# A cross network on eight cores: six products per block kept in float32 instead of four, and small work placed elsewhere

### Which function is being tuned?

```python
e = jnp.stack([tbl_f[ids[:, f]] for f in range(32)], axis=1)   # 2048 x 32 x 16
x0 = h = e
for i in range(3):                                             # W1, W2: 128 x (32*64)
    z = (x0[:, :, None, :] * h[:, None, :, :]).reshape(B, F * G, E)
    y = relu(jnp.einsum('oc,bce->boe', Ws[i], z) + bs[i][None, :, None])
    x_keep, h = (y[:, :64, :], y[:, 64:, :]) if i < 2 else (y, y)
    xs.append(x_keep)
z = jnp.sum(jnp.concatenate(xs, axis=1), axis=2)
h = jnp.concatenate([z, dense_ctx], axis=1)
y = relu(relu(h @ W_top1 + b_top1) @ W_top2 + b_top2) @ W_top3
```

### What was edited?

Each block has six whole items instead of four, three in each layer, four D items (1, 6, 11, 14) as before (then 2, 6, 11, 14), and six P items instead of eight. The relus of h_turned for layer 2 have places of their own. On VectorE the cut of the squares, both shift products and the sum of y0 and y1 (now of the block before) stand behind item 7. Gathers on GpSimd begin at item 2.

```diff
@@ -65,7 +65,7 @@
 
 
 
-KIND = ["PPDPPFDF" + "FPPDPPDF"] * STEPS
+KIND = ["PDFPFPDF" + "FPPDFPDF"] * STEPS
 ALL = tuple(range(N_ITEMS))
 
 
@@ -88,21 +88,23 @@
 
 PE_LOW_AFTER = {"D": 2, "P": 2}
 
-ACT_LAYER2 = 3
-ACT_SQ = 4
-ACT_X4 = 5
+ACT_LAYER2 = 1
+ACT_SQ = 6
+ACT_X4 = 7
 ACT_LAYER1 = 7
-ACT_H0 = (12, 13)
-ACT_Y0 = 5
-ACT_TURN = (-1, -1, 0, 1)
-ACT_Y1 = 10
-DVE_SQ = 5
-DVE_Z0 = (6, 7)
-DVE_SUM2 = 7
-DVE_SUM01 = 12
+ACT_H0 = (12, 12)
+ACT_Y0 = 6
+ACT_TURN = (-1, 0, 0, 2)
+ACT_TURN1 = (7, 7, 7, 8)
+ACT_Y1 = 11
+DVE_SQ = 7
+DVE_Z0 = (7, 7)
+DVE_SUM2 = 6
+DVE_SUM01 = 7
+DVE_LAST_SUM01 = 14
 SQ_AFTER = 2
 PE_LAYER0 = 7
-GATHER_AT = (4, 5, 5, 6, 7, 7, 8, 8)
+GATHER_AT = (2, 4, 6, 6, 7, 7, 8, 8)
 WARM = 8
 WARM_GAP = 4
 PE_TOP1 = {7: (0, 1), 13: (2,)}
@@ -578,9 +580,11 @@
                 act.wait_ge(z_ready, items_until(n, L1_END))
                 relu(h_same[0:HALF, :], acc1[0:HALF, :], bias_sb[0:HALF, 3:4])
                 relu(h_same[HALF:P, :], acc1[0:HALF, :], bias_sb[0:HALF, 3:4]).then_inc(h1_ready, 1)
-                for q in range(QUADS):
-                    rows = slice(0, QUAD) if q % 2 else slice(QUAD, HALF)
-                    relu(h_turned[q * QUAD:(q + 1) * QUAD, :], acc1[rows, :], bias_sb[rows, 3:4]).then_inc(h1_turned, 1)
+
+            def turn_h1(q):
+
+                rows = slice(0, QUAD) if q % 2 else slice(QUAD, HALF)
+                relu(h_turned[q * QUAD:(q + 1) * QUAD, :], acc1[rows, :], bias_sb[rows, 3:4]).then_inc(h1_turned, 1)
 
             def end_y1(n):
 
@@ -644,8 +648,9 @@
                 for it in ALL:
                     if of_kind(b, it, "DP"):
                         high_part(b, it)
-                    if it in ACT_TURN:
-                        turn_h0(b, ACT_TURN.index(it))
+                    for q, at in enumerate(ACT_TURN):
+                        if it == at:
+                            turn_h0(b, q)
                     if it == ACT_LAYER2 and b:
                         end_layer2(b - 1)
                     if it == ACT_SQ and b + 1 < BLOCKS:
@@ -654,10 +659,14 @@
                         take_x4(b + 1)
                     if it == ACT_LAYER1:
                         end_layer1(b)
+                    for q, at in enumerate(ACT_TURN1):
+                        if it == at:
+                            turn_h1(q)
                     if it == ACT_Y1:
                         end_y1(b)
-                    if it in ACT_H0 and b + 1 < BLOCKS:
-                        end_h0(b + 1, ACT_H0.index(it))
+                    for half, at in enumerate(ACT_H0):
+                        if it == at and b + 1 < BLOCKS:
+                            end_h0(b + 1, half)
                     if it == ACT_Y0:
                         end_y0(b)
             end_layer2(BLOCKS - 1)
@@ -740,6 +749,11 @@
                 dve.tensor_reduce(dst[:, bass.ts(n, ROWS)], src.rearrange("p (b e) -> p b e", e=EMBED),
                                   AX.X, ALU.add).then_inc(done, 1)
 
+            def sum_y01(n):
+                dve.wait_ge(y0_ready, n + 1)
+                dve.wait_ge(y1_ready, n + 1)
+                lane_sum(cin01, n, y01[:, n % 2, :], y01_summed)
+
             def sum_y2(n):
                 dve.wait_ge(y2_ready, n + 1)
                 lane_sum(cin2, n, y2[:, :], y2_summed)
@@ -776,14 +790,15 @@
                         low_part(*made)
                     if it == DVE_SQ and b + 1 < BLOCKS:
                         cut_squares(b + 1)
-                    if it in DVE_Z0 and b + 1 < BLOCKS:
-                        shift_products(b + 1, DVE_Z0.index(it))
+                    for part, at in enumerate(DVE_Z0):
+                        if it == at and b + 1 < BLOCKS:
+                            shift_products(b + 1, part)
                     if it == DVE_SUM2 and b:
                         sum_y2(b - 1)
-                    if it == DVE_SUM01:
-                        dve.wait_ge(y0_ready, b + 1)
-                        dve.wait_ge(y1_ready, b + 1)
-                        lane_sum(cin01, b, y01[:, b % 2, :], y01_summed)
+                    if it == DVE_SUM01 and b:
+                        sum_y01(b - 1)
+                    if it == DVE_LAST_SUM01 and b == STEPS - 1:
+                        sum_y01(b)
             sum_y2(BLOCKS - 1)
 
 
```

### What does the profiler show before the change?

How to read it: one execution, slowest core, us unless ns; L and a number is a source line. 1 busy time by engine, 2 the same in 40 slices (tenths; PEclk the granted TensorE clock), 3 DMA queues, 4 the chain that set the end, 5 groups by cost and what they waited for, 6 DMA issues and landing times.

```text
span 279.1 us, 2780 instructions; the slowest of 8 cores (275.7 to 279.1 us)
## 1 busy us (share of the span) xinstructions
PE 257.4 (92%) x862; PEld 158.3 (57%) x862; DVE 223.0 (80%) x210; ACT 198.1 (71%) x257; POOL 215.7 (77%) x133
## 2 busy tenths in 40 slices
PE   0899498999999999999999999999999999998996
PEld 0343264567546655666466655665567546754674
DVE  0435857998989988998899889988998899958900
ACT  2332954999399948996699849984998499919523
POOL 4875598699889988999899989998899149932900
PEclk9999889999999999999999999999999999999999
DMA  6939279559704960398019920891169720000000
GB/s 140 266 64 220 52 183 204 113 96 264 148 16 105 247 146 7 60 257 188 10 20 232 219 46 16 225 237 32 20 175 221 174 78 0 2 0 1 0 0 2
DMA packets 14113, 31.31 MB, mean 112 GB/s; under 512 B 3377, under 2 KB 9090, under 8 KB 12050
## 3 DMA queue, kind: packets, MB, share of 16 engines
q1 hardware_dynamic: 9266, 27.88, 43.8%
q10 hardware_dynamic: 2784, 2.72, 3.6%
q0 software_dynamic: 2048, 0.53, 2.0%
HBM read 30.36 MB, written 0.75 MB: 111 GB/s over the span
## 4 chain that ended last, share of the span: by engine, by line
DVE 32%; PE 26%; ACT 16%; issue 14%; DMA 6%; POOL 6%; SPq 0%; DVEq 0%
DVE z_cut L727 10%; ACT z_hi L603 8%; DVE psum L727 7%; PE psum L431 6%; PE psum L437 6%; PE psum L448 6%; POOL emb L355 6%; DVE z_lo_D L735 5%; PE psum L438 5%; DVE z L694 5%; DMA emb<-table,index_sb 3%; DVE cin L740 3%; ACT psum L524 2%; DVE zsq_cut L700 2%; DMA x<-x_rows 2%
## 5 line engine op out<-in xcount | busy, mean ns | idle before, releaser
L366 POOL TENSOR_TENSOR z_lo_P<-z_cut,z_hi 128x1024 fp32r<-128x1024 f32 x64 | 152.3, 2407 | 31.0 <-ACT z_hi L603 27.0
L437 PE MATMUL psum<-z_hi,w_hi 128*128 128x512 f32 x192 | 81.7, 425 | 10.9 <-ACT z_hi L603 9.2
L524 ACT ACTIVATE psum<-psum,bias_sb 32x512 f32<-32x512 f32 (+1 forms) x96 | 62.1, 647 | 40.5 <-issue 23.7
L727 DVE TENSOR_TENSOR z_cut<-xrep,psum 128x1024 f32<-128x1024 f32 x64 | 76.3, 1214 | 4.1 <-ACT psum L524 4.1
L438 PE MATMUL psum<-z_hi,w_lo 128*128 128x512 f32 x192 | 76.7, 400 | 0.0
L355 POOL DMA_INDIRECT emb<-table,index_sb x64 | 62.9, 983 | 15.9 <-issue 14.9
L603 ACT ACTIVATE z_hi<-z_cut 128x1024 fp32r<-128x1024 f32 x64 | 66.7, 1055 | 3.0 <-DVE z_cut L727 2.3
L431 PE MATMUL psum<-z_whole,w_full 128*128 128x512 f32 x128 | 60.2, 592 | 0.3 <-DVE z_whole L727 0.3
L437 PEld LDWEIGHTS psum<-z_hi,w_hi 128*128 128x128 f32 x192 | 36.4, 189 | 38.6 <-ACT z_hi L603 24.4
L727 DVE TENSOR_TENSOR z_whole<-xrep,psum 128x1024 f32<-128x1024 f32 x32 | 38.9, 1215 | 14.0 <-issue 8.0
L448 PE MATMUL psum<-z_lo_P,w_hi 128*128 128x512 f32 x128 | 46.4, 443 | 0.0
(11 more groups left out here) (55 smaller groups left out, 115.8 us busy)
## 6 DMA issues: line engine op xcount, KB each, us to landing
xrep<-x_rows SPq DMA_DIRECT2D x64, 256.0 KB
z<-x_rows SPq DMA_DIRECT2D x14, 512.0 KB, 7.3
x<-x_rows SPq DMA_DIRECT2D x7, 256.0 KB, 5.6
xrep<-w_cut ACTq DMA_DIRECT2D x2, 768.0 KB
emb<-table,index_sb POOLq DMA_INDIRECT x64
w_full<-w_whole ACTq DMA_DIRECT2D x1, 512.0 KB
x_rows<-emb SPq DMA_DIRECT2D x8, 64.0 KB, 1.6
wt_sb<-wt SPq DMA_DIRECT2D x2, 256.0 KB, 13.2
```

Of the source, the lines that this page charges most:

```text
L366: pool.tensor_tensor(z_lo["P"][:, slot(b, it, "P", LOW_RING["P"]), :, :], z_cut[:, slot(b, it, "P", CUT_RING), :, :], z_hi[:, slot(b, it, ...
L437: pe.matmul(acc, w_hi[:, w, m, :], z_hi[:, z, m, :], start=(first and m == 0), stop=False)
L524: return act.activation(out_, in_, ACT.Relu, bias=b)
L727: dve.tensor_tensor(z, xrep[:, b % 2, 2 * (p % MATES):2 * (p % MATES) + 2, :], h.unsqueeze(1).broadcast_to([P, 2, TOK]), ALU.mult).then_in ...
```

### What were the times without the change?

| | before |
|---|---|
| median of 3 runs | 282.81 us (281.77 to 307.12) |
| the profiled execution, time | 281.37 us |
| its span on the slowest core | 279.1 us |
| TensorE busy | 257.4 us (92%) |
| VectorE busy | 223.0 us (80%) |
| GpSimd busy | 215.7 us (77%) |
| ScalarE busy | 198.1 us (71%) |
| GpSimd subtraction z_lo_P, mean of 64 | 2407 ns |
| ScalarE copy to z_hi from z_cut, mean of 64 | 1055 ns |
| VectorE product to z_cut, mean of 64 | 1214 ns |

### What was expected?

TensorE was taken to set the pace of a 29.22 us block: floor 28.0 us plus waits of about 0.4 us makes 28.4 us, 0.8 x 7.5 = 6 us less over the run, so 277.0 us, range 273.5 to 281.5 us.

### Faster or slower?

The edit saved 2.9% of the run time.

| | before | after |
|---|---|---|
| median of 5 runs | 282.81 us (280.63 to 307.12) | 273.53 us (272.96 to 275.8) |
| the profiled execution, time; span of its slowest core | 281.37; 279.1 us | 275.8; 273.6 us |
| span of core 0 in it | 275.7 us | 268.3 us |
| TensorE busy, slowest core | 257.4 us | 257.5 us |
| GpSimd busy, slowest core | 215.7 us | 176.7 us |

The ratio after to before is 0.9712, with a 95% interval of 0.9639 to 0.9784: faster by 2.9%. The ratio leaves out the disturbed execution of 307.12 us before and the one of 274.04 us after, in which the cores of one die took 1.5% longer than those of the other at a lower clock.

A forecast was written before the change was run, and what follows sets the result against it.

The forecast's parts named there:

- TensorE sets the pace, and its floor rises to 28.0 us: Repeated block: TensorE's 27.4 us of work grows by 0.64 us, as two cut items become whole, to 28.0 us.
- Waits of 0.4 us would stay: TensorE in each block: waits of about 0.4 us in place of 1.8 us, giving a block of 28.4 us.
- the seven and a half blocks that the forecast counted: Whole run: 0.8 us saved per block over seven and a half blocks, 6 us less.
- The move of the y1 relu behind item 11's copy ends the wait there: Layer 2, item 11: the relu (0.68 us) goes behind the copy (1.03 us), which should end TensorE's 0.53 us wait.
- Two copies fewer on ScalarE and two subtractions fewer on GpSimd, off the path by themselves: Each block: about 2.1 us of copies leave ScalarE and two subtractions leave GpSimd, neither by itself on the path.
- The way to the other side, that 1.8 us of waits stay because the copy of x holds VectorE up ahead of layer 0: Rival: waits stay, 0.64 us comes on top eight times, time about 288 us; no chance of its own given.
- The other moved places: VectorE between items 7 and 8: squares, both shift products and a sum stand there, partly in 1.23 us of idle time.

### Why was the prediction right on the sign, and where it was too small?

The forecast was 277.0 us with a range of 273.5 to 281.5 us, and held a change within 2% for likelier (0.50) than a gain of over 2% (0.44). The measured 273.53 us, 2.9% faster, lies at the very edge of that range.

The main cause of the gain is that each block (29.21 us before, on core 0) is now as long as TensorE's own work, 28.10 us, and TensorE shows no wait in it. Two parts of the change did that. Six whole items in place of four took work from GpSimd and ScalarE, and the y1 relu went behind item 11's copy, for which TensorE had waited. Alone they brought 0.45 and 0.29 us a block, together 1.11 us. Steady block on core 0:

| | y1 relu behind item 10 | y1 relu behind item 11, its sum later |
|---|---|---|
| four whole items, eight subtractions on GpSimd | 29.21 us (before) | 28.92 us |
| six whole items, six subtractions on GpSimd | 28.76 us | 28.10 us |

The lower right kernel, with these two parts alone and every other operation in its old place, took 276.7 us beside 284.37 us for the kernel before (ratio 0.9747, 0.9664 to 0.9831; the whole change: 0.9712, 0.9639 to 0.9784).

**TensorE sets the pace, and its floor rises to 28.0 us: right for the kernel after, not for the one before.** The forecast took 27.4 us of work from the steps of the chain and added 2 x 0.32 us for two items that need 1.72 us as float32 instead of 1.40 us in six products. The block measured 28.10 us, and the steps of 1.72 and 0.23 us stand unchanged in the trace after. In the kernel before, though, TensorE's 27.4 us were 1.8 us short of the block, and GpSimd's 28.9 us stood nearer to it.

**Waits of 0.4 us would stay: this term was mis-sized.** The forecast gave no row for the 0.4 us, and none of it shows in a steady block: the block is 28.10 us and not 28.4, and it gave 1.11 us and not 0.8. Taken over the seven and a half blocks that the forecast counted, the 0.3 us are 2.3 of the 3.5 us by which 277.0 us was too high. The span of core 0 fell by 7.4 us, against 6 us forecast, and the medians of the slowest core by 9.3 us; the other 1.2 us of the miss are not assigned.

**The move of the y1 relu behind item 11's copy ends the wait there: right, and worth more than the idle time shown.** The profile showed 0.53 us of idle time; the relu put back alone into the kernel after lengthened the block by 0.66 us, as long as the relu itself takes (0.69 us), and gave 281.11 us beside 284.17 us for the kernel before. The idle time shown for TensorE is less here than what the wait costs, since a record of 0.39 us moves the chain on by only 0.23 us and so reaches into the wait.

**Two copies fewer on ScalarE and two subtractions fewer on GpSimd, off the path by themselves: wrong.** On GpSimd the busy share of 77% hid that in a block with gathers it had nearly nothing to spare. Eight subtractions and eight gathers take 28.9 us with the gaps between gathers; with the y1 relu and its sum moved and the old kinds kept, the block stopped at 28.92 us, at 280.4 us beside 284.37 us for the kernel before, and GpSimd waited for nobody in it. In the kernel before it had 0.3 us of waiting a block. The whole items matter because they take two 2.4 us subtractions from it: TensorE pays 0.64 us and the limit of 28.9 us goes. On VectorE such a subtraction costs half: 1.22 us here, a ratio of 1.97. The Trainium skill's page "GPSIMD Engine Reference", section "3.1 Elementwise — side-by-side cycle accounting", has 1.96 for a float32 addition of two tensors with N=2048; the trace agrees, with subtractions of 1024 elements a partition.

ScalarE's copies were on the path of the kernel before too: VectorE waited 0.94 us a block for the squares of x, which ScalarE made behind five copies. With the new kinds alone there were three copies ahead of them, that wait was gone, and the block fell to 28.76 us (281.47 us beside 284.17 us). With the y1 relu and its sum moved and the old kinds kept, the wait was still there, 1.2 us. That it was the copies, and not the new order of the items, is how the traces read; it was not tested by itself.

**The way to the other side, that 1.8 us of waits stay because the copy of x holds VectorE up ahead of layer 0: it did not come.** VectorE waits 0.74 us there, as feared, but its idle time ahead of item 8 absorbs it (1.23 us before, 0.19 us after), and TensorE shows no wait from 97 to 211 us.

**The other moved places: the forecast weighed one group of them, on VectorE, and not their order.** With the new kinds and only the y1 relu and its sum moved, a steady block is 28.10 us, so the other moves are no part of the gain in it. They are not harmless by themselves either. With the old kinds all the new places together took 291.4 us, 2.6% more than before; there the y2 relu behind item 1 waited 1.49 us for TensorE ahead of the last relu of h_turned, and VectorE stood still for 2.91 us a block until that relu came. With the squares and shift products put back alone into the kernel after, a block took 28.58 us: VectorE then had the squares, a shift product and the sum of y2 ahead of item 7's product, for which TensorE waited. Both causes are read from the timelines, and no run puts only one of these operations elsewhere.

### What carries over to other kernels?

Sum every engine's work over one steady block, gaps between its instructions included, and compare all the sums with the block: here TensorE (27.4), VectorE (27.0) and GpSimd (28.9) all lay within 2.3 us of 29.21 us, and taking the waits of one only leads to the next. A little more work on TensorE was a good trade here because it lifted a limit on GpSimd that stood above TensorE's own. The y1 relu belonged behind the copy that TensorE waits for. The new places as a whole were harmless with one string of kinds and cost 2.6% with another, so an order of small operations should be tried again when the sequence of work changes.

### What did the hardware show that was not expected?

GpSimd's time between two indirect gathers is not free time. Each gather that follows another is 0.95 us of busy time with 0.30 us idle ahead of it, in which GpSimd waits for nothing that the profile shows, so eight cost nearly 10 us a block (28.92 us less eight subtractions of 2.4 us), and its busy time was 26.63 us in a block of 28.92 us that it filled. The Trainium skill's page "Perfetto Trace Analysis", section "Identifying the Most-Contended Engine", takes GpSimd's occupancy as a fair measure; here it stood at 92% with nothing left, and the measurement decides.

A wait at the start costs more than itself on one core. In the profiled execution after, core 5 is the slowest (273.6 us, core 0: 268.3 us), and it started its first whole item at 38.0 us, core 0 at 32.2 us. Its windows at the start (length, then busy time and instructions of TensorE, of its weight loads, of VectorE, ScalarE and GpSimd, granted clock, DMA share, GB/s):

```profile
20.50:27.40 6.90, 2.81 (x5) 0.53 (x3) 2.12 (x4) 0.69 (x1) 2.22 (x3) 0.69 1.00 200
27.40:34.20 6.80, 6.80 (x13) 3.00 (x13) 3.87 (x4) 2.65 (x4) 0.00 (x0) 0.81 0.26 71
34.20:41.00 6.80, 5.26 (x19) 3.31 (x19) 6.68 (x7) 4.88 (x7) 5.55 (x3) 1.00 0.99 263
```

TensorE waited 3.96 us for a product z of layer 0 that VectorE makes, in the first of these stretches, and the granted clock was 0.69 and then 0.81 of its full 2.4 GHz in these two stretches, a mix of its two levels, before it was 1.00 again. Right behind the wait four records of layer 0 took 4.27 us; on core 0, which had no such wait and a clock of 1.00 throughout, six took 3.00 us. So core 5 lost more than the 3.96 us, though other waits at the start differ between these two cores as well, and this is one execution. What VectorE itself waited for there (4.40 us, outside the core by the profile) is left open.
